# Last stage: the rotation's rows placed between low parts, four banks for the x4 transposes; attention's first mask group loaded after bias tile 0

**Trace summary.** How to read it: one execution, slowest core, us unless ns; L and a number is a source line. 1 busy time by engine, 2 the same in 40 slices (tenths; PEclk the granted TensorE clock), 3 DMA queues, 4 the chain that set the end, 5 groups by cost and what they waited for, 6 DMA issues and landing times. The chain is left out here.

```text
span 4354.0 us, 99578 instructions
## 1 busy us (share of the span) xinstructions
PE 4111.3 (94%) x35921; PEld 3458.4 (79%) x35921; DVE 2813.8 (65%) x7615; ACT 2842.6 (65%) x4057; POOL 2891.6 (66%) x2578
## 2 busy tenths in 40 slices
PE   7896999999999999999999999789999998699997
PEld 6674888888888888888888888667777776467676
DVE  5563888888888888888888888533223322766664
ACT  4443999999999999999999999543333332333432
POOL 5663999999999999999999999542322232434342
PEclk9997999999999999999999999899999998799999
DMA  6769878787888798887878787511111212101000
GB/s 216 239 225 307 274 256 273 261 274 260 269 267 268 267 310 273 259 273 259 274 258 274 258 269 265 191 20 43 45 41 45 46 50 88 39 23 46 30 30 20
DMA packets 272429, 803.63 MB, mean 185 GB/s; under 512 B 86656, under 2 KB 136336, under 8 KB 196624
## 3 DMA queue, kind: packets, MB, share of 16 engines
q1 hardware_dynamic: 270864, 784.94, 55.7%
q10 hardware_dynamic: 1152, 12.98, 0.7%
HBM read 703.07 MB, written 94.77 MB: 183 GB/s over the span
## 5 line engine op out<-in xcount | busy, mean ns | idle before, releaser
L674 POOL TENSOR_TENSOR b_low<-b_probs 128x512 f16<-128x512 f32 x1536 | 1578.1, 1042 | 213.7 <-ACT b_probs L766 159.4
L685 DVE CUSTOM_DVE_ANT_0 b_scores<-b_s_bank,b_scores 128x512 f32<-128x512 f32 x2048 | 1409.3, 688 | 466.3 <-PE b_s_bank L852 392.5
L766 ACT ACTIVATE b_probs<-b_t_bank 128x512 f32<-128x512 f32 x2048 | 1214.0, 593 | 206.9 <-PE b_t_bank L846 154.8
L759 ACT ACTIVATE b_scores<-b_scores,b_shift 128x1024 f32<-128x1024 f32 x1024 | 1169.2, 1142 | 20.6 <-DVE b_lifted L690 20.6
L846 PE MATMUL b_t_bank<-ident,b_scores 128*128 128x128 f32 x6144 | 1002.2, 272 | 0.0
L844 PE MATMUL b_s_bank<-b_kst,b_qst 128*128 128x512 f32 x2046 | 990.6, 484 | 11.2 <-DMA b_mask_add<-mask_add 6.1
L846 PEld LDWEIGHTS b_t_bank<-ident,b_scores 128*128 128x128 f32 x6144 | 794.6, 140 | 143.5 <-issue 0.2
L832 PE MATMUL b_o_bank<-b_vh,b_probs 128*128 128x99 bf16 x8192 | 890.6, 208 | 6.5 <-POOL b_low L674 6.5
L833 PE MATMUL b_o_bank<-b_vh,b_low 128*128 128x66 bf16 x8192 | 862.5, 193 | 0.0
L832 PEld LDWEIGHTS b_o_bank<-b_vh,b_probs 128*128 128x128 bf16 x8192 | 711.6, 97 | 7.2 <-POOL b_low L674 7.2
L833 PEld LDWEIGHTS b_o_bank<-b_vh,b_low 128*128 128x128 f16 x8192 | 664.8, 98 | 23.2
(11 more groups left out here) (225 smaller groups left out, 5762.1 us busy)
## 6 DMA issues: line engine op xcount, KB each, us to landing
b_scores<-in_fside SPq DMA_DIRECT2D x512, 1024.0 KB, 6.1
b_qst<-q SPq DMA_DIRECT2D x128, 256.0 KB, 6.5
b_kst<-k SPq DMA_DIRECT2D x128, 256.0 KB, 7.8
q<-a_parts SPq DMA_DIRECT2D x32, 512.0 KB, 5.1
k<-a_parts SPq DMA_DIRECT2D x32, 512.0 KB, 9.9
v<-a_v_out ACTq DMA_DIRECT2D x8, 1584.0 KB, 5.2
b_vh<-v SPq DMA_DIRECT2D x32, 396.0 KB, 6.9
a_x_in<-in_x SPq DMA_DIRECT2D x8, 1024.0 KB, 6.1
```

The source lines that it names most:

```text
L674: pool.tensor_tensor(low[t % 2][:, c, :], probs[t % 2][:, c, :], top[t % 2][:, c, :], ALU.subtract).then_inc(pool_low, 1)
L685: dve.tensor_tensor_reduce(scores[w][:, cols], s_bank[c % SB][:, :], scores[w][:, cols], -1.0, 3.0e38, ALU.add, ALU.min, chunk_min[w % 2][ ...
L759: act.activation(scores[w][:, cols], scores[w][:, cols], ACT.Exp, bias=shift[w][:, 0:1], scale=-1.0).then_inc(exp_done, 1)
L766: act.activation(probs[w % 2][:, c, :], t_bank[c][:, :], ACT.Copy).then_inc(copied, 1)
```

**Starting point.**

| what | value |
| --- | --- |
| median of three runs | 4352.74 us |
| the profiled execution | 4355.78 us, span 4354.0 us |
| TensorE (PE) busy in the span | 4111.3 us (94%) |
| VectorE (DVE) busy | 2813.8 us (65%) |
| ScalarE (ACT) busy | 2842.6 us (65%) |
| GpSimd (POOL) busy | 2891.6 us (66%) |
| 3733 to 3830 us (start, chunk 0) | PE 80.58 us busy, granted clock 0.82 |
| 3830 to 3906 us (chunk 1) | PE 69.94 us, clock 0.98 |
| 3906 to 3981 us (chunk 2) | PE 69.29 us, clock 0.98 |
| 3981 to 4054 us (chunk 3) | PE 67.29 us, clock 1.00 |
| 4054 to 4129 us (chunk 4) | PE 69.33 us, clock 0.98 |
| 4129 to 4206 us (chunk 5) | PE 71.32 us, clock 0.93 |
| 4206 to 4277 us (chunk 6) | PE 65.56 us, clock 1.00 |
| 4277 to 4354 us (chunk 7) | PE 59.09 us, clock 0.87 |

**Computes.**

```python
# x [2, 2048, 512]: attention and feed-forward (first layer group), then:
hidden = gelu(x @ down_W.T + down_b)                       # A = 128
hidden = hidden @ expert_W[domain].T + expert_b[domain] + domain_emb[domain]
x = layernorm(hidden @ up_W.T + up_b + x) * ln_gamma + ln_beta
# rotation of neighbouring columns by theta and phi
out = stack([x0*ct + x1*st, -x0*st + x1*ct, x2*cp + x3*sp, -x2*sp + x3*cp])
# last block: one of three branches per batch
out_nr  = gelu(x @ w1_nr + b1_nr) @ w2_nr + b2_nr
out_tsr = gelu(x @ w1_tsr + b1_tsr) @ w2_tsr + b2_tsr
h = gelu(x @ w1_sr + b1_sr)                                # 1024 wide
h = gelu(h @ w2_sr + b2_sr)
out_sr = h @ w3_sr + b3_sr
y = x + where(c == 0, out_nr, where(c == 1, out_tsr, out_sr))
return layernorm(y) * gamma + beta
```

**Patch.** Last stage: GpSimd's `rotation(n + 1)` takes a list of rows, and makes rows 0 and 1 after low part 3, row 2 after low part 4, row 3 after low part 5. `last_bias(n)` moves behind the last low part. The four transposed tiles of x4 go to four banks (`x4_bank`: two t banks and y banks 0 and 1), those of x2 to y banks 2 and 3 and the t banks; the first two x2 tiles of chunk n + 2 are transposed before the last layer, the other two after its third tile, where all four stood. The low parts of the weights SR and LAST are made by GpSimd before chunk 0, that of MID by VectorE before chunk 0, where VectorE made all three within chunk 0. The order of ScalarE's weight copies, of the weight loads and of the bias choice changes accordingly; b_first is chosen ahead of the first residual. Attention: `load_mask` of tiles 1 to 3 is issued behind bias tile 0, where it stood behind bias tile 3.

```diff
--- before.py
+++ after.py
@@ -603,11 +603,10 @@
             for r in range(len(Q_PARTS) + 1):
                 load_head(sp, 0, 0, 0, r)
             load_mask(sp, 0, 0, 1, first_mask)
-            for w in range(U):
+            for w in range(RING):
                 sp.dma_start(scores[w][:, :], bias_tiles[w]).then_inc(bias_loaded[w], 16)
-            load_mask(sp, 0, 1, U, group_mask[0])
-            for w in range(U, RING):
-                sp.dma_start(scores[w][:, :], bias_tiles[w]).then_inc(bias_loaded[w], 16)
+                if w == 0:
+                    load_mask(sp, 0, 1, U, group_mask[0])
             for g in range(1, NG):
                 load_mask(sp, 0, g * U, (g + 1) * U, group_mask[g])
 
@@ -1372,17 +1371,18 @@
         h2 = sb("d_h2", [P, 2, KD, CH], F32R)
 
         ln1 = ln3
-        bias_rows = [g[:, 0, :], g[:, 1, :], kept[:, 2, :]]
+        bias_rows = [kept[:, i, :] for i in range(3)]
         experts = x4[1][:, :, :].rearrange("p s (e o) -> p (s e) o", o=AD)
         t_bank = [ctx.enter_context(nc.psum_tensor(f"d_t_bank{i}", [P, BANK], F32)) for i in range(2)]
         y_bank = [ctx.enter_context(nc.psum_tensor(f"d_y_bank{i}", [P, BANK], F32)) for i in range(KD)]
         w_bank = [ctx.enter_context(nc.psum_tensor(f"d_w_bank{i}", [P, BANK], F32)) for i in range(2)]
+        x4_bank, x2_bank = t_bank + y_bank[0:2], y_bank[2:4] + t_bank
         norm1, norm3 = Norm(sb, sem, "d_norm1", dve_gate), Norm(sb, sem, "d_norm3", dve_gate)
 
         params_in, experts_in, rows_in = sem("d_params_in"), sem("d_experts_in"), sem("d_rows_in")
         chosen_in, sr_in, mid_in, last_in = sem("d_chosen_in"), sem("d_sr_in"), sem("d_mid_in"), sem("d_last_in")
         fixed_in, bias_in = sem("d_fixed_in"), sem("d_bias_in")
-        w_top_ready, w_low_ready = sem("d_w_top_ready"), sem("d_w_low_ready")
+        w_top_ready, dve_w_low, pool_w_low = sem("d_w_top_ready"), sem("d_dve_w_low"), sem("d_pool_w_low")
         x2_loaded, y_stored = sem("d_x2_loaded"), sem("d_y_stored")
         numbered, prep, turned_done = sem("d_numbered"), sem("d_prep"), sem("d_turned_done")
         x2_turned, x2T_ready, up_b_added = sem("d_x2_turned"), sem("d_x2T_ready"), sem("d_up_b_added")
@@ -1401,7 +1401,10 @@
         weights = ((chosen_raw, w_chosen, chosen_in), (sr_raw, w_sr, sr_in), (mid_raw, w_mid, mid_in),
                    (last_raw, w_last, last_in))
         CHOSEN, SR, MID, LAST = range(PARTED)
-        parts_count = {(CHOSEN, 0): 1, (SR, 0): 2, (MID, 0): 3, (LAST, 0): 4, (CHOSEN, 1): 5, (LAST, 1): 6}
+        tops_made = {(CHOSEN, 0): 1, (MID, 0): 2, (SR, 0): 3, (LAST, 0): 4, (CHOSEN, 1): 5, (LAST, 1): 6}
+        lows_made = {(CHOSEN, 0): (dve_w_low, 1), (MID, 0): (dve_w_low, 2), (CHOSEN, 1): (dve_w_low, 3),
+                     (LAST, 1): (dve_w_low, 4), (SR, 0): (pool_w_low, 1), (LAST, 0): (pool_w_low, 2)}
+        ROTATED_AT = {KD - 1: (0, 1), KD: (2,), KD + 1: (3,)}
         block = ctx.enter_context(nc.Block())
 
         @block.sync
@@ -1434,11 +1437,11 @@
                 sp.dma_start(ln1[:, i, :], row(name).to_broadcast([P, D])).then_inc(rows_in, 16)
             sp.dma_start(up_b[:, :], row("up_b").to_broadcast([P, D])).then_inc(rows_in, 16)
             load_chosen(0)
-            sp.dma_start(sr_raw[:, :, :], tiled(io["w1_sr"])[:, :, D:2 * D]).then_inc(sr_in, 16)
-            sp.dma_start(mid_raw[:, :, :], tiled(io["w2_sr"])).then_inc(mid_in, 16)
-            load_last(0)
             for i, name in enumerate(("b2_nr", "b2_tsr", "b3_sr")):
                 sp.dma_start(bias_rows[i], row(name).to_broadcast([P, D])).then_inc(bias_in, 16)
+            sp.dma_start(mid_raw[:, :, :], tiled(io["w2_sr"])).then_inc(mid_in, 16)
+            sp.dma_start(sr_raw[:, :, :], tiled(io["w1_sr"])[:, :, D:2 * D]).then_inc(sr_in, 16)
+            load_last(0)
 
             def store(n):
                 wait_apart(sp, y_steps, (n + 1) * (2 * NS), sp_gate)
@@ -1473,9 +1476,9 @@
                 for s in range(NS):
                     pool.tensor_tensor(x2[:, s, :], x2[:, s, :], up_b[:, :], ALU.add).then_inc(up_b_added, 1)
 
-            def rotation(n):
-
-                for s in range(NS):
+            def rotation(n, rows):
+
+                for s in rows:
                     pool.wait_ge(norm1.done, n * Norm.SIZE + Norm.N_VAR + 1 + s + 1)
                     if n or s:
                         pool.wait_ge(x4_steps, (n * NS + s) * 3)
@@ -1492,6 +1495,11 @@
                     pool.tensor_tensor(x4[n % 2][:, s, :], x4[n % 2][:, s, :], b_last[batch(n)][:, :], ALU.add
                                        ).then_inc(x4b_ready, 1)
 
+            def lower_weight(which):
+                raw, (top, low), _ = weights[which]
+                pool.wait_ge(w_top_ready, tops_made[which, 0])
+                pool.tensor_tensor(low[:, :, :], raw[:, :, :], top[:, :, :], ALU.subtract).then_inc(pool_w_low, 1)
+
             def lower(i):
                 pool.wait_ge(h1_copied, (i + 1) * 2)
                 pool.tensor_tensor(h1[:, i % HELD, 1, :], g[:, i % 2, :], h1[:, i % HELD, 0, :], ALU.subtract
@@ -1499,17 +1507,18 @@
 
             residual_bias(0)
             pool.wait_ge(prep, N_ROTATION)
-            rotation(0)
+            rotation(0, range(NS))
+            lower_weight(SR)
+            lower_weight(LAST)
             for n in range(N):
                 ahead = n + 1 < N
                 if ahead:
                     residual_bias(n + 1)
                 for j in range(K1):
                     lower(n * K1 + j)
-                    if ahead and j == KD - 1:
-                        rotation(n + 1)
-                    if j == K1 - 2:
-                        last_bias(n)
+                    if ahead and j in ROTATED_AT:
+                        rotation(n + 1, ROTATED_AT[j])
+                last_bias(n)
 
         @block.vector
         def _(dve):
@@ -1614,8 +1623,8 @@
 
             def lower_weight(which, b=0):
                 raw, (top, low), _ = weights[which]
-                dve.wait_ge(w_top_ready, parts_count[which, b])
-                dve.tensor_tensor(low[:, :, :], raw[:, :, :], top[:, :, :], ALU.subtract).then_inc(w_low_ready, 1)
+                dve.wait_ge(w_top_ready, tops_made[which, b])
+                dve.tensor_tensor(low[:, :, :], raw[:, :, :], top[:, :, :], ALU.subtract).then_inc(dve_w_low, 1)
 
             def first_residual(n, s):
                 dve.wait_ge(up_done, n * NS + s + 1)
@@ -1642,7 +1651,7 @@
             def lower_x4T(n):
                 for k in range(KD):
                     dve.wait_ge(x4T_top_ready, n * KD + k + 1)
-                    dve.tensor_tensor(x4T[:, 1, k, :], t_bank[k % 2][:, :], x4T[:, 0, k, :], ALU.subtract
+                    dve.tensor_tensor(x4T[:, 1, k, :], x4_bank[k][:, :], x4T[:, 0, k, :], ALU.subtract
                                       ).then_inc(x4T_low_ready, 1)
 
             def keep(n, j):
@@ -1687,26 +1696,27 @@
             done()
             turned_gain(0)
             assert st.n == N_ROTATION, st.n
+            whole = lambda ap: ap
+            at = {name: slice(COLUMNS[name][0], COLUMNS[name][0] + COLUMNS[name][1])
+                  for name in ("b1_sr", "b1_nr", "b1_tsr")}
+            choose(((cols[:, at["b1_sr"]], [b_first[:, b, :] for b in range(B)], lambda ap: ap[:, 0:KD],
+                     (cols[:, at["b1_nr"]], cols[:, at["b1_tsr"]])),))
+            assert st.n == N_BIAS, st.n
             for s in range(NS):
                 first_residual(0, s)
             done()
             rotated(0)
             lower_weight(CHOSEN)
             lower_x4T(0)
-            whole = lambda ap: ap
-            at = {name: slice(COLUMNS[name][0], COLUMNS[name][0] + COLUMNS[name][1])
-                  for name in ("b1_sr", "b1_nr", "b1_tsr")}
+            lower_weight(MID)
             dve.wait_ge(bias_in, 16 * 3)
-            choose(((cols[:, at["b1_sr"]], [b_first[:, b, :] for b in range(B)], lambda ap: ap[:, 0:KD],
-                     (cols[:, at["b1_nr"]], cols[:, at["b1_tsr"]])),
-                    (bias_rows[2], [w[:, :] for w in b_last], whole, bias_rows[0:2])))
+            choose(((bias_rows[2], [w[:, :] for w in b_last], whole, bias_rows[0:2]),))
             assert st.n == N_CHOICE, st.n
+            done()
 
             for n in range(N):
                 ahead = n + 1 < N
                 for j in range(K1):
-                    if n == 0 and j < 3:
-                        lower_weight((SR, MID, LAST)[j])
                     if j < KD:
                         keep(n, j)
                     if ahead and j in (1, 2):
@@ -1744,12 +1754,12 @@
             def copy_x2(n):
                 for k in range(KD):
                     act.wait_ge(x2_turned, n * KD + k + 1)
-                    act.activation(x2T[:, k, :], t_bank[k % 2][:, :], ACT.Copy).then_inc(x2T_ready, 1)
+                    act.activation(x2T[:, k, :], x2_bank[k][:, :], ACT.Copy).then_inc(x2T_ready, 1)
 
             def copy_x4(n):
```

(57 more changed lines are left out.)

**Forecast.** TensorE was taken to set the last stage's pace, busy about 69 of about 75 us a chunk. Terms 24 + 21.7 - 7 + 4 + 5 = about 48 us off gave 4305 us, between 4290 and 4322.

**After the run.** Change in run time: -0.66%.

The changed kernel took 4324.66 us (median, 4324.10 to 4325.02), the kernel before 4352.59 us: 27.9 us less, a ratio of 0.9934 with a 95% interval of 0.9921 to 0.9946. Faster, as forecast, but the forecast was 4305 us with a range up to 4322, so 20 of the 48 us were missing.

What follows compares the result with a forecast made beforehand.

Steps and rivals of the forecast that it cites:

- The step that failed: Last stage: bias additions ending beside the h2 work slow VectorE, about 1 us a chunk, 7 us taken off the gain.
- The rival on the slower side: Last stage: sixteen VectorE h2 operations in each of seven chunks lose half a microsecond or more, about 4363 us; slower: 0.03.
- The rotation's split: Last stage: GpSimd returns to low parts after two rotation rows, part 4 is ready before TensorE asks; 24 us off.
- The four banks: Last stage: x4 transposes follow the middle layer at once, x2 transposes fill time until h2; 20.2 + 1.5 us off.
- The start: Start of the last stage: two bank waits and VectorE's weight subtractions go, about 4 us off.
- The clock: Last stage: TensorE's granted clock, below full in several chunks, rises with fewer waits; some 5 us returned.
- Attention: Attention: mask group 0 arrives earlier for tiles 1 to 3, but tile 4 waits for a later mask; 0 us.

**Why the prediction was too hopeful by 20 us.**

**The main cause.** The gain of 27.9 us comes from removing two waits of TensorE in the chunks of the last stage (25.4 to 3.1 us for the low parts from GpSimd, 20.2 us to nothing for the banks of the x4 transposes), and it stops there because the last bias on GpSimd was moved onto VectorE's h2 work. That is the eight VectorE operations a chunk that finish the middle layer's output, and TensorE waits for them ahead of the last layer. With the same bias additions laid between the first low parts instead, and nothing left out, the kernel took 4298.52 us against 4324.66: the place of that work costs up to 26.1 us. Of this about 3 us lie ahead of the stage in the profiled executions, where the edit changes nothing; 23.8 us lie in the stage.

**The step that failed.** The prediction saw that the bias additions would end beside the h2 work, and took 7 us off the gain for it, about 1 us in each of seven chunks. The collision cost 24 to 26 us, so this term was 17 to 19 us too small, which is most of the 20 missing. The other terms (low parts 24, banks 21.7, start 4, clock 5) add up to 54.7 us, and the kernel with the bias out of the way gained 54.2; that the sum fits so closely is partly luck, since the start and the clock were each off. In chunks 1, 2 and 5 the collision was near the estimate: 68.8 us a chunk against 67.3 us without it. But in the two chunks that reload a weight, the bias additions took 7.96 us instead of 5.97, because VectorE's weight subtraction stood in the same place, and the chunks took 73.0 and 72.4 us instead of 67.3: nearly 11 us in two chunks. The forecast had one price for all chunks and none for those two. Another 3.2 us lie in chunk 6 (66.1 against 62.9 us), and about 5 us in the start, chunk 0 and the last chunk together.

**The rival on the slower side.** The forecast named a kernel in which all sixteen VectorE operations of the h2 work lose half a microsecond or more in each of seven chunks, 56 us against a gain of 48. There are eight such operations in a chunk, twelve with the four subtractions of x4T behind them, and 56 against 48 gives 4361 us, not the 4363 stated; the 48 also had 7 us of the same collision taken off already. The collision was that rival's mechanism at a smaller size: in the changed kernel the 48 h2 operations of the six chunks between 3827 and 4240 us took 12.6 us longer than with the bias in one column only. In chunk 2 three of the eight were stretched. The gain was cut, not cancelled.

**The rotation's split: 24 us.** As an amount this was near, as a reason it was incomplete. The forecast was that TensorE would no longer wait for the low parts once the rotation's rows stood between them, and that wait did fall from 25.4 to 3.1 us. But the split alone, put into the kernel before, took 4359.00 us against 4351.19, 7.8 us slower: the bias additions, left between low parts 6 and 7, only made part 7 late instead of part 4 (26.1 us of waits). The split pays only when the bias leaves that gap. Undone alone in the changed kernel, with the bias staying last, it cost 28 us (4352.87 us). So the split and the move of the bias belong together, and no share of the gain can be given to one of them.

**The four banks: 21.7 us.** The mechanism was right: the 20.2 us wait inside the x4 transposes was gone. With both moves of GpSimd undone (the rotation in one run, the last bias behind low part 6) the kernel took 4330.16 us against 4352.67, 22.5 us less. That agrees with the amount but does not show it, as the new start of the stage and the mask order are in it too. Seen from there, both moves of GpSimd together brought only about 5.5 us, 4330.16 to 4324.66, because the bias gave back most of what the split won.

**The start: 4 us.** Up to chunk 0's first layer only 0.6 us showed: it began 71.7 us after the stage's first load, 72.3 before. The x2 transposes of chunk 1 now waited 2.1 us for their load, and the big weight subtractions given to GpSimd stretched VectorE's bias choice beside them. Timeline of the changed kernel at the start, GpSimd and VectorE:

```profile
3739.68 7.56 POOL L1501 TENSOR_TENSOR d_w_sr_low<-d_w_sr_raw,d_w_sr_top 128x2048 fp32r<-128x2048 f32 x1 [7.04 <-ACT d_w_sr_top L1752]
3747.21 4.74 POOL L1501 TENSOR_TENSOR d_w_last_low<-d_w_last_raw,d_w_last_top 128x2048 fp32r<-128x2048 f32 x1
...
3742.78 4.75 DVE L1617 TENSOR_SCALAR d_b_last<-d_kept,d_case 128x512 f32<-128x512 f32 x1
3747.56 6.61 DVE L1621 SCALAR_TENSOR_TENSOR d_b_last<-d_kept,d_case,d_b_last 128x512 f32<-128x512 f32 x2
```

Operations of 0.48 and 0.75 us in the kernel before took 4.75 us for one and 6.61 us for two. VectorE was free of the preparation at 3759 us. How much this cost was not measured apart. Two of the three weight subtractions moved from VectorE to GpSimd, and all three out of chunk 0, and chunk 0 itself became 8.0 us shorter; its wait for a low part fell from 9.9 to 3.1 us there. How much of the 8.0 belongs to the start is open, so its 4 us are neither shown nor refuted.

**The clock: 5 us.** The granted clock of chunks 1, 2 and 5 went from 0.98, 0.98 and 0.93 to 1.00, while chunk 3, with its new wait, went from 1.00 to 0.95. With the bias between the first low parts, the windows of chunks 1 to 5 all had 1.00. So in most chunks the clock rose where TensorE waited less, as assumed, and part of what the bias cost came through it. It is no strict rule: chunk 3 had 1.00 in the kernel before, with about 5.7 us of idle time in its 73.4. The term was too small rather than too large: TensorE's busy time over the stage, with the same 2320 matmuls, fell from 574.2 to 561.4 us, 12.8 us less. Not all of that need be the clock.

**Attention: 0 us.** The first mask group in its new place let GpSimd start tile 1 at 404.00 us instead of 408.98, and tile 4 still waited for a later mask, to 423.71 instead of 424.04. The last stage's first load was issued at 3675.23 us before and 3677.59 after, but the five other kernels with the new order had it between 3674.63 and 3676.49, so those 2.4 us cannot be laid to the change. The order alone was not timed.

**What to carry to other kernels.**

- When work is moved off one engine's critical gap, look at what its new place overlaps, in every kind of iteration: here one reloading chunk paid about 5 us where an ordinary one paid 1.5. A helper operation that nobody needs soon belongs where the engine that it slows has slack.
- A wait for one of several items queued on an engine is removed only if the queue as a whole fits. Moving the four rows let part 4 through and held part 7.
- Two edits that only pay together look useless or harmful when tried apart (+7.8 us for one of them here); undo them from the finished kernel as well before judging.

**What the runs showed of the hardware.**

VectorE operations with two operands in SBUF grow when a GpSimd addition runs beside them: the h2 operations from 750 and 690 ns in the mean to 1064 and 957, the longest from 754 to 1785 ns. In the changed kernel's trace, 14 of the 32 multiply-additions of the h2 work overlapped a GpSimd addition and took 1.01 to 1.79 us; the other 18 took 0.74 to 0.75. GpSimd's four additions grew too, from 5.07 us to 5.97 and 7.96. The Trainium skill, "SBUF — State Buffer", section "Who interferes with whom", says that a VectorE instruction with two SBUF inputs contends with a GpSimd one that reads SBUF. The same page of the Trainium skill, section "SBUF: two separate sides", says that whichever of the two starts first gets the shared ports for the whole instruction and the other is blocked. The traces agree with both: the first h2 operation of chunk 2 began inside an addition and ended 0.55 us after it did.

Operations with one tensor operand in SBUF were held as well: the multiplication into d_kept took 979 ns beside the bias additions against 482, and the small operation above took 4.75 us, ending 0.29 us after the GpSimd subtraction that had begun before it. An addition with one operand in PSUM was not touched, from the timeline of the changed kernel:

```profile
3762.16 1.30 POOL L1505 TENSOR_TENSOR d_h<-d_g,d_h 128x512 fp32r<-128x512 f32 x1 [0.59 <-ACT d_h L1788]
...
3763.10 0.67 DVE L1632 TENSOR_TENSOR d_x<-d_t_bank,d_x 128x512 f32<-128x512 f32 x1
```

It began inside the GpSimd operation and took its usual 0.67 us. In the kernel with the bias between the first low parts, 17 of the 28 additions of this line overlapped a GpSimd operation, and all took 0.67 to 0.68 us. I had not expected that the price of a collision depends so much on what queues behind it: nearly the same four GpSimd additions cost TensorE 1.5 us in one chunk and over 5 us in another.
